# A graph attention layer over eight cores: the order of its head, its flags, its sums and its end, and who casts the first values of pass two

**Profile.** The page is one execution under the profiler, slowest core; times in us unless marked ns, Lnnn a source line. Parts: engine busy times, 40 slices in busy tenths (PEclk is TensorE's granted clock), DMA queues, the critical chain, the costliest instruction groups (busy, mean ns, idle before and its releaser), DMA issues.

```text
span 233.9 us, 7285 instructions; the slowest of 8 cores (231.5 to 233.9 us)
## 1 busy us (share of the span) xinstructions
PE 211.4 (90%) x3265; PEld 203.3 (87%) x3265; DVE 209.2 (89%) x292; ACT 197.2 (84%) x224; POOL 32.4 (14%) x66
## 2 busy tenths in 40 slices
PE   1999989999799999999997799999999999979930
PEld 1689849999699999999997799999999999969920
DVE  3559868989999999999999999999999999993683
ACT  2489777999999999989999999999999999951230
POOL 2105829200000000000000000101000001001450
PEclk9998899999999999999999999999999999997995
DMA  6999999999999999999923211202020202000011
GB/s 119 283 263 142 98 87 88 85 87 88 87 85 87 83 84 84 88 88 87 79 36 88 49 24 29 44 5 48 4 48 3 49 3 49 0 3 1 3 45 45
DMA packets 9663, 16.18 MB, mean 69 GB/s; under 512 B 1056, under 2 KB 3360, under 8 KB 9632
## 3 DMA queue, kind: packets, MB, share of 16 engines
q0 software_dynamic: 5616, 10.28, 48.4%
q1 hardware_dynamic: 3872, 5.31, 8.4%
q10 hardware_dynamic: 144, 0.13, 0.2%
HBM read 38.47 MB, written 0.52 MB: 167 GB/s over the span
## 4 chain that ended last, share of the span: by engine, by line
DVE 61%; PE 13%; issue 13%; ACT 9%; DMA 2%; POOL 1%; POOLq 0%; SPq 0%; DVEq 0%
DVE mask L551 21%; DVE mask L533 21%; DVE vals L640 7%; ACT mask L391 6%; DVE fbuf L648 6%; PE ps L307 5%; PE ps L357 3%; PE ps L292 3%; DMA x_all<-in_xT 2%; PE ps L353 2%; ACT vals L436 1%; ACT hp L408 1%; DVE hp L669 1%; POOL rstd L932 1%; DVE stats L804 0%
## 5 line engine op out<-in xcount | busy, mean ns | idle before, releaser
L357 PE MATMUL ps<-vals,mask 128*128 128x132 f16 x2048 | 182.0, 220 | 0.0
L391 ACT ACTIVATE mask<-d_bc,s_all 128x1024 fp8e4<-128x1024 f32 x157 | 165.3, 1145 | 0.0
L357 PEld LDWEIGHTS ps<-vals,mask 128*128 128x128 fp8e4 x2048 | 160.0, 97 | 0.0
L353 PE MATMUL ps<-vals,x_all 128*128 128x132 f16 x512 | 91.4, 223 | 2.0 <-DVE mask L551 2.0
L353 PE MATMUL ps<-vals,adj_low 128*128 128x132 f16 x512 | 89.8, 221 | 2.1 <-DVE mask L551 2.0
L533 DVE TENSOR_SCALAR mask<-d_bc,neg_s 128x1024 fp8e4<-128x1024 f32 x99 | 70.4, 742 | 0.5 <-ACT hp L408 0.5
L353 PEld LDWEIGHTS ps<-vals,x_all 128*128 128x128 fp8e4 x512 | 49.7, 97 | 3.1 <-DVE mask L551 2.6
L353 PEld LDWEIGHTS ps<-vals,adj_low 128*128 128x128 fp8e4 x512 | 49.2, 96 | 2.8 <-DVE mask L551 2.4
L551 DVE SCALAR_TENSOR_TENSOR mask<-mask,adj_low 128x1024 int32<-128x1024 int32 (+1 forms) x26 | 38.0, 1461 | 1.3 <-ACT mask L391 1.3
L551 DVE SCALAR_TENSOR_TENSOR mask<-mask,x_all 128x1024 int32<-128x1024 int32 (+1 forms) x26 | 37.8, 1459 | 0.0
L910 POOL DMA_DIRECT2D vals<-fbuf x7 | 5.2, 736 | 148.0 <-DVE fbuf L648 138.5
(11 more groups left out here) (87 smaller groups left out, 71.4 us busy)
## 6 DMA issues: line engine op xcount, KB each, us to landing
adj_low<-in_adj POOLq DMA_DIRECT2D x16, 256.0 KB, 23.1
x_all<-in_adj POOLq DMA_DIRECT2D x16, 256.0 KB, 59.0
x_all<-in_xT SPq DMA_DIRECT2D x6, 512.0 KB, 10.2
vals<-fbuf POOLq DMA_DIRECT2D x7, 264.0 KB, 3.3
x_all<-in_xT SPq DMA_DIRECT2D x4, 256.0 KB, 11.6
x_res<-in_x_own SPq DMA_DIRECT2D x1, 512.0 KB, 7.3
out<-y SPq DMA_DIRECT2D x3, 128.0 KB, 1.8
w_in<-in_weights ACTq DMA_DIRECT2D x1, 128.0 KB, 2.9
```

Of the source, the lines that this page charges most:

```text
L353: nc.tensor.matmul(ps[:, b, HP * 2 * PW:SETS * 2 * PW].rearrange("p (l h v) -> p l h v", l=2, h=HP), adj_unit(u)[:, j, m], v.rearrange("p ...
L357: last = nc.tensor.matmul(ps[:, b, h * 2 * PW:(h + 1) * 2 * PW].rearrange("p (l w) -> p l w", l=2), mask_of(k, j, h)[:, m], v[:, :, h * PW ...
L391: return nc.scalar.activation(mask_of(k, j, h), d_bc[:, i * HP + h, :], ACT.Sign, bias=s_all[:, at:at + 1], saturate=False)
```

**Timings so far.**

- median of 3 runs: 236.08 us (236.04 to 236.75)
- the profiled execution, its own time: 235.65 us
- its span, slowest core (cores: 231.5 to 233.9): 233.9 us
- busy: TensorE, VectorE, ScalarE, GpSimd: 211.4, 209.2, 197.2, 32.4 us

**Task.**

```python
h_prime = (x @ weight.T).reshape(n, heads, f_out)
alpha_src = jnp.sum(h_prime * att_src, axis=-1)
alpha_dst = jnp.sum(h_prime * att_dst, axis=-1)
C = alpha_src[None, :, :] + alpha_dst[:, None, :]
adj_t = adj_matrix.T[..., None]
tau = adj_t * jnp.exp(jnp.maximum(0.2 * C, C))
att_weights = tau / jnp.sum(tau, axis=1, keepdims=True)
z = jnp.einsum('mnh,nhf->mhf', adj_t * att_weights, h_prime)
x = _layernorm(x + z.reshape(n, heads * f_out) + bias, axis=-1)
```

**Change tried.** Constants, and the orders that go with them. In the head the target of head two is spread behind the last projection, and the one of head three behind the product with the maxima (`mx_diag`); a sign and the 12 products of zeros leave the head; ScalarE's signs and casts of the first units stand in another order, and so do `pack_unit(2)` and `low_parts(0)` on VectorE. The last 4 units of pass two, not 5, are done block by block; the sums of pass one leave PSUM one unit of signs earlier; units 50, 52 and 53 have one compare fewer and one sign more; value group 8, the first of pass two, is cast by a transfer. In the end the last two blocks form one group with plain operations for both, ScalarE and not VectorE makes the negative scaled mean, and the last two blocks are stored by two queues. Cut, with a line or so around each change:

```diff
@@
     PAIRED = range(UNITS + 4, 60, 2)
-    EDGE = [1, 5]
+    EDGE = [1, 4]
     CH = 4
@@
     NV = 3
-    CAST_FROM = VCHUNKS + 1
+    CAST_FROM = VCHUNKS
     XLOADS = [512, 512, 1024, 1024, 1024, 1024, 1024, 1024, 512, 512]
@@
     EARLY_COMPARES = ((3, 0, 0), (4, 0, 1), (5, 1, 0), (6, 1, 1), (7, 2, 0), (8, 2, 1), (10, 3, 0), (11, 3, 1), (11, 3, 2))
-    EARLY_SIGNS = ((3, 0), (5, 0), (7, 1), (9, 1), (11, 2), (13, 2), (15, 3))
+    EARLY_SIGNS = ((3, 0), (5, 0), (7, 1), (9, 1), (11, 2), (13, 2))
     FIRST_PACK = 9
@@
     WEIGHTS_AT = 10
-    SUMS_AT = 3
+    SUMS_AT = 2
     HIGH_AT = 2
...
     ENDS_AT = UNITS + 22
-    KEEP_WARM = 12
     HELPED = 3
-    GROUPS = [(0, 2), (2, 2), (4, 2), (6, 1), (7, 1)]
+    GROUPS = [(0, 2), (2, 2), (4, 2), (6, 2)]
@@
             return PAIRS[:2] if k % 3 else PAIRS[:1]
-        return PAIRS[:2] if k % 3 and k < ENDS_AT else PAIRS[:1]
+        return PAIRS[:2] if k % 3 and k < ENDS_AT - 4 else PAIRS[:1]
@@
         pool_residual = sem("pool_residual")
+        mean_negated = sem("mean_negated")
         nmean_ready = sem("nmean_ready")
@@
             sp.wait_ge(y_ready, 1)
-            sp.dma_start(out_t[:, BLKS - 1:BLKS, :], y[:, BLKS - 1:BLKS, :]).then_inc(out_stored, 16)
-            sp.wait_ge(out_stored, 16 * len(GROUPS))
+            sp.dma_start(out_t[:, BLKS - 2:BLKS - 1, :], y[:, BLKS - 2:BLKS - 1, :]).then_inc(out_stored, 16)
+            sp.wait_ge(out_stored, 16 * (len(GROUPS) + 1))
...
         def _(pe):
-            def zero_products(n, bank):
-                for _ in range(n):
-                    nc.tensor.matmul(ps[:, bank, 0:P], zeros16[:, :], zeros16[:, :], start=True, stop=True)
             pe.wait_ge(zeros_ready, 1)
@@
                     spread_target(1, 1)
-                if c == CHUNKS - 2:
-                    pe.wait_ge(dbc_scalar, 2 * HP)
-                    spread_target(2, 0)
-            spread_target(2, 1)
+            pe.wait_ge(dbc_scalar, 2 * HP)
+            spread_target(2, 0)
             pe.wait_ge(consts_ready, 1)
...
             nc.tensor.transpose(ps[0:MAXIMA, 0, 0:P], mx[:, :], ident[:, :]).then_inc(mxT_ready, 1)
+            spread_target(2, 1)
+            pe.wait_ge(diag_ready, 1)
+            nc.tensor.matmul(ps[:, 1, 0:MAXIMA], ones[:, :], mx_diag[:, :], start=True, stop=True).then_inc(mxa_ready, 1)
             pe.wait_ge(h_copied, CHUNKS)
             spread_target(3, 0)
-            pe.wait_ge(diag_ready, 1)
-            nc.tensor.matmul(ps[:, 1, 0:MAXIMA], ones[:, :], mx_diag[:, :], start=True, stop=True).then_inc(mxa_ready, 1)
             spread_target(3, 1)
-            zero_products(KEEP_WARM, 0)
@@
                     copy_target(1, 1)
-                if c == CHUNKS - 1:
-                    copy_target(2, 0)
-                    copy_target(2, 1)
                 for at, k in EARLY_SIGNS:
...
                         j, h = scalar_pairs(k)[turn % 2]
-                        closing = turn % 2 == len(scalar_pairs(k)) - 1
                         act.wait_ge(s_copied, 1)
...
                         last = sign(k, j, h)
-                        if closing:
+                        if turn % 2:
                             last.then_inc(signs_ready, 1)
...
+            copy_target(2, 0)
+            copy_target(2, 1)
             act.wait_ge(shifted, 1)
@@
-            def signs(k):
+            def signs(k, done=0):
                 if k >= NMASK:
                     act.wait_ge(units_done, k - NMASK + 1)
-                for j, h in scalar_pairs(k)[2 if k == EARLY_SIGNED else 0:]:
+                for j, h in scalar_pairs(k)[done:]:
                     last = sign(k, j, h)
@@
             for u in range(FIRST_UNITS):
-                if u == 0:
-                    copy_target(3, 0)
                 act.wait_ge(first_f, u + 1)
...
                 if u == 0:
+                    copy_target(3, 0)
                     copy_target(3, 1)
...
             nc.scalar.activation(e12[:, QC:SC, 1], s_shift[:, QC:SC], ACT.Exp, scale=0.2).then_inc(exps_ready, 1)
-            for j, h in scalar_pairs(EARLY_SIGNED)[:2]:
-                sign(EARLY_SIGNED, j, h)
+            signs(EARLY_SIGNED - 1)
+            j, h = scalar_pairs(EARLY_SIGNED)[0]
+            sign(EARLY_SIGNED, j, h)
             high_parts(0)
-            for k in range(EARLY_SIGNED, TOTAL):
+            signs(EARLY_SIGNED, 1)
+            for j, h in scalar_pairs(EARLY_SIGNED + 1)[:2]:
+                sign(EARLY_SIGNED + 1, j, h)
+            high_parts(1)
+            signs(EARLY_SIGNED + 1, 2)
+            for k in range(EARLY_SIGNED + 2, TOTAL):
                 signs(k)
-                if k == EARLY_SIGNED:
-                    high_parts(1)
-                elif k % VU == HIGH_AT and k // VU + 1 < CAST_FROM:
+                if k % VU == HIGH_AT and k // VU + 1 < CAST_FROM:
                     high_parts(k // VU + 1)
@@
                 b0, nb = GROUPS[e]
-                act.wait_ge(nmean_ready, e + 1)
+                act.wait_ge(var_ready, e + 1)
+                nc.scalar.mul(nmean[:, b0:b0 + nb], mv[:, b0:b0 + nb, 0], -1.0).then_inc(mean_negated, 1)
+                act.wait_ge(mean_negated, e + 1)
+                act.wait_ge(rstd_ready, e + 1)
                 for o in range(b0, b0 + nb):
+                    nc.scalar.activation(nmean[:, o:o + 1], nmean[:, o:o + 1], ACT.Identity,
+                                         scale=rstd[:, o:o + 1]).then_inc(nmean_ready, 1)
+                for o in range(b0, b0 + nb):
+                    act.wait_ge(nmean_ready, o + 1)
                     nc.scalar.activation(y[:, o, :], y[:, o, :], ACT.Identity, bias=nmean[:, o:o + 1],
@@
                 nc.scalar.copy(raw[:, b, :, PW:2 * PW], block_sums(b)[:, :, PW:2 * PW]).then_inc(low_out, 1)
-                for e in range(len(GROUPS) - 3):
+                for e in range(len(GROUPS) - 2):
                     b0, nb = GROUPS[e]
...
                         normalize_group(e)
-            normalize_group(len(GROUPS) - 3)
             normalize_group(len(GROUPS) - 2)
+            act.wait_ge(y_ready, 2)
+            act.dma_start(out.rearrange("(b p) f -> p b f", p=P)[:, BLKS - 1:BLKS, :], y[:, BLKS - 1:BLKS, :]).then_inc(out_stored, 16)
@@
             product(0)
+            pack_unit(2)
             low_parts(0)
-            pack_unit(2)
             product(1)
@@
-            def weigh_and_add(e):
-                own = own_of(e)
-                b = own.start
+            def weigh(e):
+                own = own_of(e)
                 after_step(e)
-                for h in range(HP):
-                    last = nc.vector.scalar_tensor_tensor(totals(own)[:, 0, h, :], totals(own)[:, 0, h, :],
-                                                          w_m[:, (PASSES - 1) * HP + h, b:b + 1], masked(own, 1)[:, 0, h, :],
-                                                          ALU.mult, ALU.add)
-                step(e, last)
-            def divide_and_add(e):
-                own = own_of(e)
-                b = own.start
+                step(e, nc.vector.tensor_tensor(totals(own), totals(own), weights_of(own, PASSES - 1), ALU.mult))
+            def add_masked(e):
+                own = own_of(e)
                 after_step(e)
-                for h in range(HP):
-                    cols = slice(LAST.start + h * FO, LAST.start + (h + 1) * FO)
-                    last = nc.vector.scalar_tensor_tensor(y[:, b, cols], totals(own)[:, 0, h, 0:FO], rden[:, b, h:h + 1],
-                                                          x_res[:, b, cols], ALU.mult, ALU.add)
-                step(e, last)
+                step(e, nc.vector.tensor_tensor(totals(own), totals(own), masked(own, 1), ALU.add))
+            def add_residual(e):
+                own = own_of(e)
+                dve.wait_ge(divided, e + 1)
+                step(e, nc.vector.tensor_tensor(y[:, own, LAST], y[:, own, LAST], x_res[:, own, LAST], ALU.add))
@@
                 nc.vector.tensor_scalar(rstd[:, own], mv[:, own, 1], EPS, None, ALU.add).then_inc(var_ready, 1)
-            def negate_mean(e):
-                own = own_of(e)
-                dve.wait_ge(rstd_ready, e + 1)
-                nc.vector.scalar_tensor_tensor(nmean[:, own], mv[:, own, 0], -1.0, rstd[:, own], ALU.mult, ALU.mult).then_inc(nmean_ready, 1)
@@
-            def single(e):
-                weigh_and_add(e)
-                invert(e)
-                divide_and_add(e)
-                moments(e)
-                variance(e)
-                add_eps(e)
-            sums(0)
-            quotient(0)
-            sums(1)
-            spread_of(0)
-            quotient(1)
-            negate_mean(0)
-            sums(2)
-            spread_of(1)
-            quotient(2)
-            negate_mean(1)
-            sums(3)
-            spread_of(2)
-            single(3)
-            negate_mean(2)
-            sums(4)
-            negate_mean(3)
-            single(4)
+            for e in range(HELPED):
```

(21 more changed lines are left out.)

**Outcome.** Change in run time: -1.1%.

| | before | after |
|---|---|---|
| median | 236.06 us (236.03 to 236.75, 4 runs) | 233.88 us (232.65 to 234.48, 4 runs) |
| ratio, 95% interval | | 0.9893 [0.9853, 0.9933] |
| profiled execution, its span | 235.65, 233.9 us | 233.49, 231.8 us |
| spans of the cores | 231.5 to 233.9 us | 229.4 to 231.8 us |

A forecast was written before the change was run, and what follows sets the result against it. VectorE was taken to set the pace from 53 us to the last flags, with ScalarE just as full; the gain was in the tail, ending near 226.6 instead of 230.8 us: 236.1 - 4.2 = 231.9 us, range 230.3 to 234.3.

The forecast's parts named there:

- most of the 1.5 us lost at the lower clock should go: Tail: TensorE's wait shortens too, recovering most of 1.5 us lost at a granted clock of 0.66 from 210 to 215 us.
- VectorE about 0.9 us earlier from there on: Head: one 1.16 us sign leaves, signs fill ScalarE's idle time, and VectorE runs about 0.9 us earlier after the last projection.
- the earlier sums merely exchange TensorE's wait for the copies for one on flags: Pass two: moving sums earlier only swaps which wait TensorE has; no gain, last packed flags near 209.7 instead of 209.5 us.
- The way to the other side: Cast queued behind loads lands 12 us after its product, needed after 6.7; VectorE stalls 5.3 us: 237.2 us; slower 0.11.

**Why the prediction was right about the direction and half wrong about the size.**

The forecast was 231.9 us, 4.2 less than the 236.1 before; 233.88 was measured, 2.2 less, inside the range of 230.3 to 234.3.

**The main cause is the tail.** Put into the kernel before by itself (four units block by block and four groups of two, with the order of the head, the flags, the sums and the cast left as they were), it took 231.83 us against 234.94, 0.9857 [0.9811, 0.9903]: 3.1 us. The traces of the whole change show the same two terms on core 2, the slowest core after: 12.34 to 9.91 us from the first to the last copy of a closed block, and 6.7 to 6.0 us from the last copy to the last result. The forecast had 2.5 us for the first, which is right, and 6.3 us for the way from the last copy to the end, where 6.0 was measured.

The sum on core 2 is +1.3 us for the first copy, -2.4 between the copies and -0.7 behind them: -1.8. Over the eight cores of the two profiles the first copy came 1.3 us later on the mean: the last flags 0.55 us later, and TensorE 0.7 us further behind them than before. The missing part of the 4.2 us is in the first copy, and in a term that only core 1 had.

**The two halves of the tail need each other.** In the old kernel one unit less, alone, gained only some 0.5 us on cores at full clock (231.55 us on six against 232.0 on sixteen), because VectorE spends 3.18 us on a block that ends by itself, and blocks that close 1.42 us apart pile up before it: the end came 7.7 us behind the last copy instead of 6.7. With the pairs VectorE takes up the last sums 0.35 us behind the copy.

**The step that failed by its size: most of the 1.5 us lost at the lower clock should go.** That loss was read on one core. Core 1, whose rows the sum was made from, ran its tail at the lower clock in that execution (granted 0.66 from 210 to 215 us) and no other core did: its copies took 13.95 us from the first to the last, those of the other seven 12.34 or 12.35. Core 2 ended 0.2 us earlier than core 1 without such a loss. Core 1 did gain 4.5 us, from 233.9 to 229.4; but the time is that of the slowest of eight cores, and for the others the term was 0.

**The step that failed: "VectorE about 0.9 us earlier from there on".** In the two profiles VectorE began the low parts of value group 5, near 88 us, 0.8 to 2.2 us earlier on six cores and 0.3 later on two, 0.9 earlier on the mean. That fits the forecast, but executions differ by as much: with the old head, in the kernel that had the new tail alone, they began at 88.4 us on the mean, and in the changed kernel at 88.5. The lead was not kept. At the low parts of group 8, near 123 us, VectorE was between 0.5 us earlier and 1.3 later, 0.4 later on the mean. In between it waited 0.3 to 1.8 us for loads of the adjacency on seven of the eight cores, for which it had not waited before on any core. The last of them landed at 122.3 us on the mean and not at 120.2, and the pack that needs it began as it landed, on all eight cores.

Why they landed later isn't known. On another chip the changed kernel, with the same head and the same cast, had its last load at 119.0 to 120.7 us and waited for none, so the new order does not always bring the wait. On core 2 the transfer of the first cast landed 7.0 us after its issue, beside the last loads; the median of the eight casts is 3.2. The Trainium skill, "DMA: Bandwidth & Descriptors", section "Issuing engines are not separate DMA queues", states that transfers run on the same 16 DMA engines and interleave, whichever engine issued them. The 7.0 against 3.2 us fits that; as GpSimd issued both the loads and the cast, the trace does not show the part on several issuing engines.

**The step that failed on the slowest core: "the earlier sums merely exchange TensorE's wait for the copies for one on flags".** The exchange came, 2.4 us at 128 us for 2.3 us at 140.6, but it was not harmless, and the forecast set nothing down for TensorE being behind when the flags are done. On core 2 the last flags were ready 0.6 us earlier than before (210.3 against 210.9 us), yet the first copy came 2.6 us behind them instead of 0.7. From 143 us on TensorE never waits there, so whatever it is late it stays late.

Two things make it late in the traces. The first is the tail itself: a unit that is no longer done block by block is done for all blocks before the first one closes. As an estimate, that is 7 x 0.35 = 2.5 us more of products ahead of the first copy (0.35 us is the difference of 1.77 and 1.42), against 1.8 us that TensorE waited for flags behind the copies in the kernel before. With the tail alone changed the first copy was behind the last flags by more than the old 0.7 us on all eight cores: by 1.1 us on the two that kept the full clock at 128 to 136 us. The second is the lower clock behind a wait of 2.3 or 2.4 us. With the tail alone the six cores that had it were 1.7 to 1.9 us behind, 0.6 to 0.8 us more than the two without. In the kernel before, the two cores that had it waited 1.0 and 1.1 us for flags later and the other six 1.8, 0.7 to 0.8 us less. In the changed kernel the five cores that had it at 140 to 148 us ended at 230.8 to 231.8 us, the three without at 229.4 to 229.7; on one of the five the last flags were 1.6 us late as well. That is a coincidence in one trace and no experiment.

With the sums put one unit later, on another chip, the six full-clock cores in the profiles had neither the lower clock nor a backlog, and cores at full clock averaged 229.3 to 229.4 us; with six of the adjacency's loads left out they averaged 228.4 to 228.6. Beside them only two such cores of the changed kernel were seen, at 229.1 and 229.2. How the missing 2 us split between the late loads, this wait and the clock behind it is therefore not settled.

**The flags came near the forecast.** Three compares of VectorE became signs, and the last flags were ready at 209.8 us on core 1 (209.7 forecast, 209.5 before). Over the eight cores they came from 0.6 us earlier to 1.6 later than before, 0.55 later on the mean, where 0.2 was forecast. On all eight VectorE now waits 0.8 to 1.9 us for ScalarE's last sign.

**The way to the other side was small.** The forecast's rival had the cast landing 12 us after its product and a stall of 5.3 us. It landed 7.6 us after it on core 2, and VectorE lost no more than 0.2 us by it: its low parts began 1.32 us behind the start of the pack ahead of them instead of 1.14.

**What to carry to other kernels.**

When the time is that of the slowest core, make the sum on more than one core: a loss that stands on one core's timeline only is worth nothing to the others. A saving ahead of a stretch is kept only as far as the next thing that sets the pace there, here the loads of the adjacency; look up how far ahead of its use the last of them lands, and how much that differs between executions (1.3 to 2.3 us ahead in one, nothing in the other), before carrying a gain past it. Work that is moved ahead of a close is not saved: count whether the engine has the idle time to take it there. And when blocks are made to close faster, the engine that finishes them must take fewer microseconds for one than their distance: 3.18 against 1.42 us ate 1.0 of the 2.4 us gained, and pairs gave it back.

**What the runs showed of the hardware that was not expected.**

Beside the full clock and its falls of a few microseconds a granted clock of 0.81 stood for some 150 us. On one chip most cores had it while, in some executions, one or two pairs of neighbouring cores kept their full clock. It ended near 170 to 176 us with TensorE as busy as before. Core 4 of the kernel before with four units block by block (columns: stretch, length, PE busy, PEclk, DMA share, GB/s):

```profile
60.00:120.00 60.00, 60.00 (x890) 0.81 0.99 82
176.00:184.00 8.00, 8.00 (x141) 1.00 0.20 39
```

The kernel before took 246.6 to 246.8 us there and 234.9 to 236.1 us on chips where no core showed it. The Trainium skill, "TensorE: Matmul & The Clock Gate", section "Part 1: The HAM clock gate (the "warmup" mystery)", names a third state of 13/16 (81.2%) that takes the whole die while several cores run dense matmuls. The level agrees with the 0.81 here; the whole die does not, as the spans and clocks of one die with one unit more in the changed kernel show:

```profile
core 0: 243.4 us, clock 0.868
core 1: 243.1 us, clock 0.867
core 2: 233.0 us, clock 0.981
core 3: 232.3 us, clock 0.980
```

The same wait of 2.3 to 2.4 us is followed by the lower clock on some cores and not on others: on two of eight in the kernel before, five after, six with the tail alone. What decides it isn't shown. Where the lower clock follows, TensorE is 0.6 to 0.8 us later: in the kernel before 1.0 and 1.1 us of waits for flags are left of 1.8, and with the tail alone the first copy comes 1.7 to 1.9 us behind the last flags instead of 1.1.
